# Macaron attention block: query parts stored once, laid out by pairs, in four part buffers

**Profile.** The page is one execution under the profiler, slowest core; times in us unless marked ns, Lnnn a source line. Parts: engine busy times, 40 slices in busy tenths (PEclk is TensorE's granted clock), DMA queues, the critical chain, the costliest instruction groups (busy, mean ns, idle before and its releaser), DMA issues.

```text
span 842.7 us, 24933 instructions
## 1 busy us (share of the span) xinstructions
PE 602.6 (72%) x10750; PEld 465.7 (55%) x10750; DVE 474.5 (56%) x1504; ACT 290.2 (34%) x454; POOL 231.0 (27%) x236
## 2 busy tenths in 40 slices
PE   6214999721755789998999989899878312999750
PEld 2102566510333679887888878788766101567540
DVE  6776232153741658686868776768769777222210
ACT  3940234250443233433333424233321770143310
POOL 2301567764334000000000000005130000748863
PEclk9655699975785689999999999999997755599985
DMA  5095123326398847473757464545352651213332
GB/s 139 3 264 149 47 33 46 38 26 162 112 222 240 135 52 118 65 124 59 111 73 117 66 117 66 100 81 117 82 123 60 200 173 32 50 23 43 46 28 19
DMA packets 104603, 79.29 MB, mean 94 GB/s; under 512 B 25753, under 2 KB 97586, under 8 KB 104370
## 3 DMA queue, kind: packets, MB, share of 16 engines
q1 hardware_dynamic: 91042, 62.78, 36.2%
q0 software_dynamic: 13440, 14.95, 11.1%
q10 hardware_dynamic: 16, 0.00, 0.0%
HBM read 50.64 MB, written 27.01 MB: 92 GB/s over the span
## 4 chain that ended last, share of the span: by engine, by line
PE 49%; POOL 15%; DVE 13%; issue 11%; DMA 7%; ACT 2%; SPq 1%; DVEq 0%; POOLq 0%; ACTq 0%
PE banks L1077 12%; PE banks L1144 7%; PE banks L1134 6%; PE banks L1103 6%; POOL out_dram L581 5%; PE banks L1080 5%; POOL x_mid L581 5%; POOL arena L570 3%; DMA key_parts<-arena 3%; DMA x_mid<-arena 2%; PE banks L1095 2%; DVE arena L1440 1%; PE banks L1006 1%; PE banks L954 1%; PE banks L941 1%
## 5 line engine op out<-in xcount | busy, mean ns | idle before, releaser
L820 ACT ACTIVATE arena<-banks 128x1024 f32<-128x1024 f32 x96 | 101.7, 1059 | 196.4 <-PE banks L1103 196.4
L1440 DVE TRANSPOSE_TENSOR_REDUCE arena<-banks 128x32 f32<-128x1024 f32 x96 | 120.2, 1252 | 39.4 <-PE banks L1080 32.7
L1077 PE MATMUL banks<-arena 128*128 128x32 bf16 x3072 | 126.5, 194 | 11.3 <-DMA arena<-key_parts 4.7
L1077 PEld LDWEIGHTS banks<-arena 128*128 128x128 bf16 x3072 | 106.0, 100 | 33.6 <-issue 29.7
L570 POOL DMA_INDIRECT arena<-table,arena x64 | 61.7, 965 | 114.3 <-DVE arena L1350 95.4
L1080 PE MATMUL banks<-arena 96*128 96x64 bf16 x1536 | 80.7, 197 | 5.2 <-issue 5.2
L630 POOL COPY arena<-arena 128x576 f32<-128x576 f32 x8 | 5.3, 668 | 285.9 <-PE banks L1134 283.0
L751 ACT ACTIVATE arena<-banks,arena 128x512 f32<-128x512 f32 x64 | 44.1, 688 | 95.0 <-PE banks L1006 95.0
L1144 PE MATMUL banks<-arena 128*32 128x128 f32 x1536 | 64.5, 304 | 4.0 <-issue 3.9
L1006 PE MATMUL banks<-arena 128*128 128x512 f32 x128 | 65.5, 649 | 1.8 <-DVE arena L1382 1.8
L1080 PEld LDWEIGHTS banks<-arena 96*128 96x128 bf16 x1536 | 61.8, 100 | 5.5 <-issue 5.5
(11 more groups left out here) (196 smaller groups left out, 912.7 us busy)
## 6 DMA issues: line engine op xcount, KB each, us to landing
query_parts<-arena SPq DMA_DIRECT2D x8, 768.0 KB, 5.3
arena<-query_parts SPq DMA_DIRECT2D x16, 384.0 KB
table<-arena SPq DMA_DIRECT2D x2, 2176.0 KB, 11.8
arena<-in_L_ffn_fc2s_dram SPq DMA_DIRECT2D x4, 1024.0 KB, 10.4
arena<-query_parts SPq DMA_DIRECT2D x16, 256.0 KB
arena<-query_parts SPq DMA_DIRECT2D x32, 128.0 KB
key_parts<-arena SPq DMA_DIRECT2D x8, 384.0 KB, 6.1
arena<-query_parts SPq DMA_DIRECT2D x16, 192.0 KB
```

The source lines that it names most:

```text
L820: nc.scalar.activation(dst, psum[:, 2 * r:2 * r + 2, :].rearrange("p u (h n) -> p u h n", h=H), ACT.Exp, scale=HD ** -0.5).then_inc(s_prob, 1)
L1077: pe.matmul(sc[:, :, 2 * a:2 * a + 2], rel_k[:, y:y + P], q_st[:, r, :, q0 + 2 * a:q0 + 2 * a + 2], start=(a == 0), stop=False, skip_group ...
L1440: step(v.tensor_reduce(mp, psum[:, 2 * (s % 3):2 * (s % 3) + 2, :].rearrange("p u (h n) -> p (u h) n", n=32), AX.X, ALU.max, apply_transpo ...
```

**Old kernel.**

- measured, median of 3: 843.13 us
- profiled execution: 844.42 us
- its span: 842.7 us
- TensorE matmul busy: 602.6 us (72%)
- VectorE busy: 474.5 us (56%)
- ScalarE busy: 290.2 us (34%)
- GpSimd busy: 231.0 us (27%)
- first and last store of query parts issued at: 222.0 and 271.0 us
- DMA over the span: 79.29 MB, mean 94 GB/s

**Computes.**

```python
# x: 16 sequences x 256 tokens x 128; 16 heads of 8
x = x + 0.5 * ffn(layernorm(x))          # 8 experts, each takes its 512 best tokens
x = x + attn(layernorm(x))
x = x + 0.5 * ffn(layernorm(x))

def attn(x):
    Q, K, V = heads(x @ Wq.T), heads(x @ Wk.T), heads(x @ Wv.T)
    scores = (einsum('bhqd,bhkd->bhqk', Q, K)
              + einsum('bhqd,qkd->bhqk', Q, pek[k - q + 128, clipped])) / sqrt(8)
    a = softmax(where(causal, scores, -inf))
    out = einsum('bhqk,bhkd->bhqd', a, V) + einsum('bhqk,qkd->bhqd', a, pev[same index])
    return merge(out) @ Wo.T
```

**Patch.** The second image of the queries is no longer made or stored: the stacked buffer loads the plain parts in both halves, and the even columns are multiplied by a mask (1 in lanes 0 to 47, 0 in lanes 48 to 95) after the load. For the first pair VectorE and ScalarE do this for 8 heads each; for the later ones GpSimd does it for 16 heads in one instruction. Parts in memory are laid out by pairs, so that the 16 heads of one lane and pair lie in one run. There are four part buffers of each kind, and relative queries are loaded first. Waits for stores follow the new buffers.

```diff
-        qs = nc.dram_tensor("query_parts", [2, 3, HD, H, TOK], BF16).ap()
-        ks = nc.dram_tensor("key_parts", [3, HD, H, TOK], BF16).ap()
+        qs = nc.dram_tensor("query_parts", [NP, 3, HD, H, PT], BF16).ap()
+        ks = nc.dram_tensor("key_parts", [NP, 3, HD, H, PT], BF16).ap()
...
-        k_part = place(2 * 3 * 256, ...)
-        q_part = place(2 * QP, at_pair)
+        k_part = place(4 * 3 * 256, ...)
+        q_part = place(4 * 3 * 256, at_pair)
...
+        def relative_queries(pr, r):
+            for n, c, lanes in run_lanes():
+                yield q_st[lanes, r, :, :], qs[pr, 0:n].rearrange("w d h n -> (w d) h n")
+
+        def stacked(pr, r):
+            for n, c, lanes in run_lanes():
+                yield q_two[lanes, r, :, c, :], qs[pr, 0:n, :, c:H:2].rearrange("w d h n -> (w d) h n")
+                yield k_two[lanes, r, :, :], ks[pr, 3 - n:3, :, c:H:2].rearrange("w d h n -> (w d) h n")
+
+        def even_queries(r, heads):
+            return q_st[0:96, r, heads, 0:PT:2]
...
@@ sync, parts
-                    if i % 2 == 0:
-                        dst = qs[:, :, :, :, PT * (i // 2):PT * (i // 2) + PT].rearrange("c w d h n -> (d h) (c w) n")
-                        src = q_part[:, i // 2 % 2, 0:2 * QP].rearrange("p (a n) -> p a n", n=512)
...
+                    part, src = (ks, k_part) if i % 2 else (qs, q_part)
+                    sp.dma_start(part[i // 2].rearrange("w d h n -> (d h) w n"), src[:, i // 2 % 4]).then_inc(s_pst[i % 8], 16)
@@ gpsimd, parts
-                    if i % 2 == 0:
-                        step(third)
-                        third = pool.tensor_copy(odd_queries(i, 1), odd_queries(i, 0))
-                    third.then_inc(s_part, 1)
@@ gpsimd, in each pair but the last
+                        pool.wait_ge(s_qst[1 - r], 16 * Q_LOADS * ((pr + 1) // 2 + 1))
+                        even = even_queries(1 - r, slice(0, H))
+                        pool.tensor_scalar(even, even, keep[0:96], None, ALU.mult).then_inc(s_even, 1)
@@ scalar, parts
-                    if i >= 4:
-                        act.wait_ge(s_pst[i % 4], 16 * (i // 4))
+                    if i >= 8:
+                        act.wait_ge(s_pst[i % 8], 16 * (i // 8))
@@ scalar, ahead of the pairs
-                for i in range(4):
-                    act.wait_ge(s_pst[i], 16 * (NP // 2))
+                act.wait_ge(s_qst[0], 16 * Q_LOADS)
+                even = even_queries(0, slice(H // 2, H))
+                nc.scalar.activation(even, even, ACT.Identity, scale=keep[0:96]).then_inc(s_even, 1)
+                all_parts_stored(act, range(8))
@@ tensor, at the start of each pair
+                    pe.wait_ge(s_even, pr + 2)
@@ vector, ahead of the pairs
-                for i in (0, 2):
-                    dve.wait_ge(s_pst[i], 16 * (NP // 2))
+                dve.wait_ge(s_qst[0], 16 * Q_LOADS)
+                even = even_queries(0, slice(0, H // 2))
+                v.tensor_scalar(even, even, keep[0:96], None, ALU.mult).then_inc(s_even, 1)
+                all_parts_stored(dve, range(0, 8, 2))
```

More of the change, by code:

```diff
@@ L68, in macaron_block @@
         RUNS = ((0, 3), (3, 5), (5, 6))
-        LOADS = 6 * len(RUNS)
+        LOADS, Q_LOADS = 4 * len(RUNS), 2 * len(RUNS)
         BIG = 1e30
@@ L170, in macaron_block @@
         own_q = place(4)[0]
+        keep = place(1)[0]
         lane_i, lane_f = place(1)[0].bitcast(I32), place(1)[0]
@@ L179, in macaron_block @@
         anT = place(NT * D, at_probs + NT * D)[0]
-        k_part = place(2 * 3 * 256, at_probs + 2 * NT * D)[0].bitcast(BF16).rearrange("p (r w n) -> p r w n", r=2, w=3)
-        QP = 3 * 512
-        q_part = place(2 * QP, at_pair)[0].bitcast(BF16).rearrange("p (r n) -> p r n", r=2)
+        k_part = place(4 * 3 * 256, at_probs + 2 * NT * D)[0].bitcast(BF16).rearrange("p (r w n) -> p r w n", r=4, w=3)
+        q_part = place(4 * 3 * 256, at_pair)[0].bitcast(BF16).rearrange("p (r w n) -> p r w n", r=4, w=3)
         rest = place(2 * 512, at_probs + 2 * NT * D + 3072)[0].rearrange("p (r n) -> p r n", r=2)
@@ L245, in macaron_block @@
         s_pj, s_p1, s_p1r = sem("projection_ready"), sem("first_part_ready"), sem("rest_ready")
-        s_p2, s_part, s_pst = sem("second_part_ready"), sem("parts_ready"), [sem(f"parts_stored{i}") for i in range(4)]
+        s_p2, s_part, s_pst = sem("second_part_ready"), sem("parts_ready"), [sem(f"parts_stored{i}") for i in range(8)]
         s_vp, s_vr = sem("values_projected"), sem("values_read")
@@ L249, in macaron_block @@
         s_zero = sem("attention_buffers_cleared")
-        s_qz = sem("query_parts_cleared")
+        s_keep, s_even = sem("even_mask_ready"), sem("even_queries_cleared")
+        s_qst = [sem(f"relative_queries_loaded{i}") for i in range(2)]
         s_load = [sem(f"pair_loaded{i}") for i in range(2)]
@@ L329, in macaron_block, with run_lanes, parts_in_memory, all_parts_stored @@
         TAIL_BANK = (O_BANK, 0, 2, 3, 1)
-        def stacked(pr, r):
+        def run_lanes():
             for a, b in RUNS:
                 for c in range(2):
[L335 to L341, removed]
+                    yield b - a, c, slice((TERMS * c + a) * HD, (TERMS * c + b) * HD)
+        def relative_queries(pr, r):
[7 more added lines that the diff above has]
+            return q_st[0:96, r, heads, 0:PT:2]
+        def parts_in_memory(engine, pr):
+            for i in (2 * pr, 2 * pr + 1):
+                engine.wait_ge(s_pst[i % 8], 16 * (i // 8 + 1))
+        def all_parts_stored(engine, of):
+            for i in of:
+                engine.wait_ge(s_pst[i], 16 * (2 * NP // 8))
         def load_sums(engine, c):
@@ L378, in part_of @@
             if i % 2:
[L379 to L384, removed]
+                return k_part[:, i // 2 % 4, 2 - w, :]
+            return q_part[:, i // 2 % 4, w, :]
         @block.sync
@@ L434, in attention @@
                 sp.dma_start(rel_v, bass.AP(pv_ext.tensor, 0, [[HD, P], [1, 2 * P * HD]])).then_inc(s_rv, 16)
-                loads = list(stacked(0, 0))
+                queries, loads = list(relative_queries(0, 0)), list(stacked(0, 0))
                 for i in range(2 * NP):
                     sp.wait_ge(s_part, i + 1)
-                    if i % 2 == 0:
-                        dst = qs[:, :, :, :, PT * (i // 2):PT * (i // 2) + PT].rearrange("c w d h n -> (d h) (c w) n")
-                        src = q_part[:, i // 2 % 2, 0:2 * QP].rearrange("p (a n) -> p a n", n=512)
[L441 to L444, removed]
+                    part, src = (ks, k_part) if i % 2 else (qs, q_part)
+                    sp.dma_start(part[i // 2].rearrange("w d h n -> (d h) w n"), src[:, i // 2 % 4]).then_inc(s_pst[i % 8], 16)
                     if i == 4:
-                        for b in range(2):
-                            sp.wait_ge(s_pst[b], 16)
+                        parts_in_memory(sp, 0)
                         sp.wait_ge(s_zero, 1)
                     for _ in range(2):
-                        if i >= 4 and loads:
+                        if i >= 4 and queries:
+                            sp.dma_start(*queries.pop(0)).then_inc(s_qst[0], 16)
+                        elif i >= 4 and loads:
                             sp.dma_start(*loads.pop(0)).then_inc(s_first, 16)
@@ L466, in pair @@
                     first, last = isinstance(pr, int) and pr == 0, isinstance(pr, int) and pr == NP - 1
-                    if first:
-                        for i in (2, 3):
-                            sp.wait_ge(s_pst[i], 16 * (NP // 2))
+                    queries = [] if last else list(relative_queries(pr + 1, 1 - r))
                     loads = [] if last else list(stacked(pr + 1, 1 - r))
+                    if not last:
+                        parts_in_memory(sp, pr + 1)
                     def load_in(slots):
@@ L476, in load_in @@
                                 for _ in range(2):
-                                    sp.dma_start(*loads.pop(0)).then_inc(s_load[1 - r], 16)
+                                    if queries:
+                                        sp.dma_start(*queries.pop(0)).then_inc(s_qst[1 - r], 16)
+                                    else:
+                                        sp.dma_start(*loads.pop(0)).then_inc(s_load[1 - r], 16)
                     load_in((0, 1))
@@ L602, in attention @@
             def attention():
-                pool.memset(q_part.rearrange("p r n -> p (r n)").bitcast(F32), 0.0).then_inc(s_qz, 1)
+                step(pool.memset(keep, 1.0))
+                pool.affine_select(out=keep, in_=keep, compare_op=ALU.is_ge, fill=0.0, base=TERMS * HD - 1,
+                                   pattern=[[0, 1]], channel_multiplier=-1).then_inc(s_keep, 1)
                 pool.memset(v_all[:, :, :, HD:HD + 1], 1.0)
@@ L611, in third_part @@
                     pool.wait_ge(s_p2, i + 1)
-                    third = pool.tensor_tensor(part_of(i, 2), rest[:, i % 2, :], part_of(i, 1), ALU.subtract)
```

(28 more changed lines are left out.)

**Estimate beforehand.** The stretch from attention input to the first pair was taken as bound by DMA traffic; a 12 us gain from halved query stores plus about 1 us from shorter engine chains gave 830 us, range 821 to 838.

**After the run.** The kernel now needs 7.3% more time.

The kernel became slower: 907.23 us, the median of 4 runs (900.96 to 907.94), against 842.75 us (841.69 to 845.27) for the kernel before on the same occasion. The ratio is 1.0733, 95% interval 1.0692 to 1.0774. The forecast was 830 us.

The account below looks back on a forecast made before the run.

Parts of the forecast that it names:

- GpSimd has room for the later masks: In pairs 1 to 7, GpSimd makes the masks in its idle time while TensorE limits the pair, at no cost.
- A mask of 4096 elements takes about 6 us: In later pairs, GpSimd's mask takes about 6 of 40 us, scaled from its copy of 768 elements in 1.05 us.
- The way in which it could end slower: GpSimd's multiply slows VectorE's reductions or holds seven pair starts by 3 us each: 21 us lost, 851 us; slower 0.06.
- Halving the query stores wins about 12 us ahead of the pairs: Before the first pair, 3.1 MB less to store at 225 to 230 GB/s saves up to 14 us, put at 12.
- The first pair's masks: On VectorE and ScalarE, some 2 us each while the last stores are in flight, so they cost nothing.
- The layout by pairs: Ahead of the pairs, longer runs in memory make the relative queries' loads a little quicker; no size given.
- the 13 us forecast: Total gain ahead of the pairs: 12 us from smaller query stores plus about 1 us from shorter engine chains.

**Why the prediction was wrong.**

**The main cause.** One GpSimd instruction of 11.7 us in each of seven pairs, the mask of the even queries for the next pair, makes VectorE stand still. Each mask multiplies 4096 elements on 96 lanes in one instruction. In six pairs VectorE's next cast (64 x 8 elements, fp32 to bf16, SBUF to SBUF) then ends only 0.02 to 0.03 us after the multiply; in the first pair a subtraction of the same size takes 9.50 us instead of 0.16. Together this is 68.3 us more than usual. TensorE, which waits for what VectorE does next, idles 66.7 us for it, where it was 5.8 before. With the same multiply cut into 16 instructions the kernel took 833.7 us instead of 907.2; with it left out, 836.4, so the seven instructions cost 70.9 us; and the kernel before with nothing but such a multiply on unrelated data added took 903.1 us against 844.7. The Trainium skill says this in "SBUF — State Buffer", section "Who interferes with whom": GpSimd and VectorE share one pair of SBUF ports, a copy or cast in a 2-port mode, or an instruction with two SBUF inputs beside a GpSimd instruction that reads SBUF, contends for it, and whoever issues first has it for the whole instruction. The trace agrees on which instructions are held: a cast took 10.29 us and the subtraction with two SBUF inputs 9.50 us, while a transpose with one SBUF input and reductions out of PSUM kept their 0.21 to 0.22 us beside the multiply. It agrees on the whole instruction for the casts only, as the subtraction came free 2.0 us before the multiply ended. That this cast runs in such a mode is taken from the rule; the runs show only that it is held.

**GpSimd has room for the later masks, as it is busy for 0.67 of the 40 us of a pair.** This step failed. The prediction put the seven masks at no cost, because GpSimd was otherwise idle; they cost 70.9 us. With masks that took more GpSimd time, 106.7 us in 112 instructions, the kernel took 833.7 us; with 81.9 us in 7 instructions it took 907.2. The room to ask for was VectorE's: how long its next short instruction may wait.

**A mask of 4096 elements takes about 6 us.** Mis-sized. It was scaled from a copy of 768 elements in 1.05 us, 1.37 ns each; the multiply took 11.7 us, 2.86 ns each. GpSimd's time by itself cost nothing: cut into pieces the masks took 15.2 us a pair, still fit into it, and the kernel was fast. But a held cast waits for all that is left of the instruction, so the size of the loss follows its length.

**The way in which it could end slower.** The prediction named it, with 6% and 851 us: the multiply takes longer and slows VectorE's reductions, or holds the start of a pair. The engine and the instruction were right. The mechanism was not: the 96 large reductions took 120.2 us before and after, casts and a subtraction were held instead, and TensorE is shown waiting for no mask. It put the loss at 3 us a pair, where VectorE was held for 68.3 / 7 = 9.8 us.

**Halving the query stores wins about 12 us ahead of the pairs.** Right in direction, too large. The first maxima began 4.6 us earlier in the changed kernel, and 5.5 to 8.5 us earlier in five variants of it, which differ from it in this stage at most by the layout in memory; each is one profile. The prediction divided 3.1 MB by 225 to 230 GB/s and took that rate as given. The rate fell: 219, 175 and 212 GB/s in the three stretches from 232 to 271 us, where it was 225, 230 and 238. GpSimd had made the last part by 254.6 us, but SyncE issued the last store at 262.6 us, as it sends the first pair's loads between the stores and one issue took 3.91 us; before, the last query store was issued 0.01 us after its part. So DMA traffic stopped being the only limit, and by this reading the rest of the gain was lost to the order and pace of one issuing queue. That this queue is the limit is read from the chain and was not tried by itself.

**The first pair's masks.** Right: VectorE's took 2.28 us and ScalarE's 2.59 us, both were over by 255.6 us, and the first maxima waited for later things. Beside VectorE's multiply GpSimd was slow: its last subtraction ahead of the pairs began 1.0 us after it and took 2.18 us, where the other 15 took 1.09. That delay did not count, as SyncE stored this part only at 262.6 us.

**The layout by pairs.** The prediction gave it "a little quicker" loads ahead of the pairs. There nothing shows: without the later masks the first maxima began at 266.3 us with the new layout and at 266.7 us with the old one, while the kernels with the new layout alone range from 266.3 to 270.3. Inside the pairs it counts: with the masks in pieces the kernel took 833.7 us with the new layout and 846.3 with the old one, and without the later masks 836.4 and 846.9. But that is not a gain over the kernel before, which had the old layout too (with two images of the queries). From the first to the last maxima the kernel before took 340.6 us; with the masks in pieces it was 336.4 us in the new layout and 352.7 in the old one. So, by one profile each, something else in the change made the pairs 12.1 us longer (9.2 without the later masks), and the new layout made up for it. What it is was not tested.

**How near the changed kernel could come to 830 us.** With the masks in pieces it took 833.7 us. Its profiled execution has a span of 829.5 us, 13.2 less than before. Of this 7.3 us lie ahead of the pairs, where the prediction put all of its gain, 4.2 in the pairs and 1.7 behind them. By the medians it is 10.2 us faster than the kernel before (843.9 us). That this is close to the 13 us forecast is partly luck, as not all of it came from where the prediction saw it.

**What to carry to other kernels.**

Before work is moved to an idle GpSimd, ask which VectorE instructions run beside it. If there are casts or copies within SBUF, or operations with two SBUF inputs, each may wait for most or all of the GpSimd instruction under way: keep GpSimd's instructions short (here 16 of 1.0 us in place of one of 11.7 us took 73.6 us off the kernel), or move the work elsewhere. An instruction whose time suddenly is that of another engine's instruction, ending 0.02 to 0.03 us after it, is the mark to look for. And bytes taken from a DMA-bound stage pay back at the old rate only while nothing else, such as one queue that issues everything, comes next. After such a change compare also the stages that it was not meant for: here the pairs became longer by one part of it and shorter by another.

**What the runs showed of the hardware that was not expected.**

- A cast of 64 x 8 elements took up to 11.4 us beside a GpSimd multiply, and 0.17 us without it. All 13 held casts of two kernels ended 0.02 to 0.03 us after the multiply. In one pair the cast began 0.02 us ahead of the multiply, ran in 0.17 us, and the subtraction behind it was held instead; it ended 2.0 us before the multiply.
- One case shows the other direction: a GpSimd subtraction that began during VectorE's multiply of 96 x 2048 elements took 2.18 us in place of 1.09.
- Between back-to-back GpSimd pieces VectorE does get its turn: held casts took 0.28 to 0.53 us there. Cut in 16, the multiply takes 1.0 us a piece, 15.2 us in all instead of 11.7, and that did not matter.
- GpSimd's multiply took 11.69 us for every second 16-bit element of 96 lanes, the same for bf16 and for 16-bit integers.
- The layout by pairs, with runs of 16 KB instead of 1 KB for the relative queries and the same bytes, made the changed kernel 10.6 and 12.7 us faster. DMA packets of the main queue fell from 87,970 to 76,450. The gain shows as less idle time of TensorE with no visible cause (14.7 against 24.4 us) and as fewer busy us of the same matmuls (590.0 against 598.2).
